# The axial attention stage: both row passes first, values prepared beside the pass before, and all taps of the local convolution on 32 x 32 tiles of TensorE

## What was changed

- The local convolution runs wholly on TensorE, in the linear stage. A tap is a diagonal 32 x 32 matrix; four row groups (32 channels each) times four column groups (four chunks of pixels) make sixteen tiles, and four sets (2 blocks x 2 halves of the image) of 25 taps x 16 matmuls are placed after four of the linear products. ScalarE and VectorE move the sums to a side buffer, 16 transfers a set put them into place.
- Axial passes go rows of block 0, rows of block 1, columns of block 0, columns of block 1. The values of the next pass are turned beside 8 of the 16 items of the pass before, into a second buffer.
- The copies of the turned probabilities go to VectorE, and in the column passes every second one to ScalarE.
- The column copies of queries and keys go from ScalarE to GpSimd; the queries of block 0 get a buffer of their own.
- Product banks are doubled, score banks go from three to two. The row results overwrite V.

```diff
-TAPS_ON_TENSOR = (CENTRE, 2, 7, 17, 22, CENTRE - 1, CENTRE + 1)
-LOCAL_BESIDE_LINEAR = 5
+TAP_ORDER = (CENTRE,) + tuple(t for t in range(LT) if t != CENTRE)
+CHUNKS_AT_ONCE = P // HD
+SETS = CB * NCH // CHUNKS_AT_ONCE
+SET_AFTER = (19, 27, 35, 42)
...
-        self.bias = n.sb("b_local", [P, CB])
-        self.diag = n.sb("w_diagonal", [P, CB, len(TAPS_ON_TENSOR), P])
-        self.ps = n.ps("ps_local", [P, CH])
+        self.bias = n.sb("b_local", [P, CB, HPB])
+        self.eye = n.sb("eye_folded", [P, HD])
+        self.diag = n.sb("w_diagonal", [P, CB, LT, HD])
+        self.stage = n.sb("local_aside", [P, HPB, CH])
+        self.ps = n.ps("ps_local", [P, HPB, CH])
...
+    def diagonals(self, dve):
 
         for b in range(CB):
-            for i, t in enumerate(TAPS_ON_TENSOR):
-                pool.tensor_scalar(self.diag[:, b, i, :], ident[:, :], self.w[:, b, t:t + 1], None,
-                                   ALU.mult).then_inc(self.diag_ready, 1)
-
-    def chunk_on_tensor(self, pe, b, c):
-
-        k = b * NCH + c
+            dve.tensor_tensor(self.diag[:, b, :, :], self.eye[:, :].unsqueeze(1).to_broadcast([P, LT, HD]),
+                              self.w[:, b, :].unsqueeze(2).to_broadcast([P, LT, HD]), ALU.mult).then_inc(self.diag_ready, 1)
+
+    def taps(self, pe, k):
+
+
+
+        b, h = divmod(k, SETS // CB)
         if k == 0:
-            pe.wait_ge(self.diag_ready, CB * len(TAPS_ON_TENSOR))
+            pe.wait_ge(self.diag_ready, CB)
         else:
-            pe.wait_ge(self.begun, k)
-        for i, t in enumerate(TAPS_ON_TENSOR):
-            dy, dx, y0, y1, x0, x1 = tap_area(c, t)
-            mm = pe.matmul(padded(self.ps[:, :], SIDE)[:, y0 - c * ROWS:y1 - c * ROWS, x0:x1], self.diag[:, b, i, :],
-                           padded(self.V_[:, b, :], SIDE)[:, y0 + dy:y1 + dy, x0 + dx:x1 + dx],
-                           start=i == 0, stop=i == len(TAPS_ON_TENSOR) - 1)
+            pe.wait_ge(self.taken_act, HPB // 2 * k)
+            pe.wait_ge(self.taken_dve, HPB // 2 * k)
+        for t in TAP_ORDER:
+            for r in range(HPB):
+                rows = slice(r * HD, (r + 1) * HD)
+                for j in range(CHUNKS_AT_ONCE):
+                    c = h * CHUNKS_AT_ONCE + j
+                    dy, dx, y0, y1, x0, x1 = tap_area(c, t)
+                    mm = pe.matmul(padded(self.ps[j * HD:(j + 1) * HD, r, :], SIDE)[:, y0 - c * ROWS:y1 - c * ROWS, x0:x1],
+                                   self.diag[rows, b, t, :],
+                                   padded(self.V_[rows, b, :], SIDE)[:, y0 + dy:y1 + dy, x0 + dx:x1 + dx],
+                                   start=t == TAP_ORDER[0], stop=t == TAP_ORDER[-1], tile_position=(r * HD, j * HD))
         mm.then_inc(self.summed, 1)
 
-    def begin(self, act, b, c):
-
-        act.wait_ge(self.summed, b * NCH + c + 1)
-        act.activation(self.L[:, b, c * CH:(c + 1) * CH], self.ps[:, :], ACT.Identity,
-                       bias=self.bias[:, b:b + 1]).then_inc(self.begun, 1)
-
-    def steps(self, dve, b, k):
-        for c, t in self.left[b][:k]:
-            dy, dx, y0, y1, x0, x1 = tap_area(c, t)
-            out = padded(self.L[:, b, :], SIDE)[:, y0:y1, x0:x1]
-            src = padded(self.V_[:, b, :], SIDE)[:, y0 + dy:y1 + dy, x0 + dx:x1 + dx]
-            dve.wait_ge(self.begun, b * NCH + c + 1)
-            if self.count > 1:
-                dve.wait_ge(self.done, self.count - 1)
-            dve.scalar_tensor_tensor(out=out, in0=src, scalar=self.w[:, b, t:t + 1], in1=out,
-                                     op0=ALU.mult, op1=ALU.add).then_inc(self.done, 1)
-            self.count += 1
-        del self.left[b][:k]
+    def take_act(self, act, k):
+
+        act.wait_ge(self.summed, k + 1)
+        if k:
+            act.wait_ge(self.placed, 16 * HPB * CHUNKS_AT_ONCE * k)
+        for r in range(HPB // 2):
+            act.activation(self.stage[:, r, :], self.ps[:, r, :], ACT.Identity,
+                           bias=self.bias[:, k // (SETS // CB), r:r + 1]).then_inc(self.taken_act, 1)
+
+    def take_dve(self, dve, k):
+
+        dve.wait_ge(self.summed, k + 1)
+        if k:
+            dve.wait_ge(self.placed, 16 * HPB * CHUNKS_AT_ONCE * k)
+        for r in range(HPB // 2, HPB):
+            dve.tensor_scalar(self.stage[:, r, :], self.ps[:, r, :], self.bias[:, k // (SETS // CB), r:r + 1], None,
+                              ALU.add).then_inc(self.taken_dve, 1)
+
+    def place(self, sp, k):
+
+        b, h = divmod(k, SETS // CB)
+        sp.wait_ge(self.taken_act, HPB // 2 * (k + 1))
+        sp.wait_ge(self.taken_dve, HPB // 2 * (k + 1))
+        for r in range(HPB):
+            for j in range(CHUNKS_AT_ONCE):
+                c = h * CHUNKS_AT_ONCE + j
+                sp.dma_start(self.L[r * HD:(r + 1) * HD, b, c * CH:(c + 1) * CH],
+                             self.stage[j * HD:(j + 1) * HD, r, :]).then_inc(self.placed, 16)
 
...
-        turned_v = n.sb("turned_v", [P, TILES, P])
-        v1 = n.sb("v1", [P, PX])
+        turned_v = n.sb("turned_v", [P, 2, TILES, P])
...
-        SS = 3
+        SS = 2
         ps_s = n.ps("ps_s", [P, SS, CH])
         ps_t = n.ps("ps_t", [P, 2, CH])
-        ps_v = n.ps("ps_v", [P, 2, CH])
+        ps_v = n.ps("ps_v", [P, 2, 2, CH])
 
...
-        passes = [(b, d) for b in range(CB) for d in range(2)]
-        items = [(p, u, j) for p in range(len(passes)) for u in range(UNITS) for j in range(HPB)]
+        passes = [(b, d) for d in range(2) for b in range(CB)]
+        NP = len(passes)
+        items = [(p, u, j) for p in range(NP) for u in range(UNITS) for j in range(HPB)]
         NI = UNITS * HPB
-        queries = (Q[:, 0, :], L[:, 1, :], Q[:, 1, :], K[:, 0, :])
-        keys = (K[:, 0, :], Q[:, 0, :], K[:, 1, :], Q[:, 0, :])
-        needs_permuted = (0, 1, UNITS, 2 * UNITS + 1)
+        N = len(items)
+        GROUPS = TILES // 4
+        GROUP_AT = (3, 5, 6, 8, 9, 11, 12, 14)
+        COPIES = ((Q[:, 0, :], K[:, 0, :]), (K[:, 0, :], Q[:, 1, :]), (Q[:, 1, :], K[:, 1, :]))
+        queries = (Q[:, 0, :], Q[:, 1, :], QT[:, :], K[:, 0, :])
+        keys = (K[:, 0, :], K[:, 1, :], Q[:, 0, :], Q[:, 1, :])
+        copies_needed = (0, 0, 1, 3)
+
+        use_of_v, use_of_item, by = {}, {}, []
+        for g in range(GROUPS):
+            use_of_v[0, g] = len(by)
+            by.append("act" if g % 2 == 0 else "dve")
+        for i in range(N):
+            p = i // NI
+            if p + 1 < NP and i % NI in GROUP_AT:
+                use_of_v[p + 1, GROUP_AT.index(i % NI)] = len(by)
+                by.append("act" if p + 1 == NP - 1 else "dve")
+            use_of_item[i] = len(by)
+            by.append("act" if passes[p][1] == 1 and i % 2 == 1 else "dve")
+
+        def wait_moved(eng, use):
+
+            eng.wait_ge(moved[by[use]], by[:use + 1].count(by[use]))
 
...
+            @block.gpsimd
+            def _(pool):
+                for k, (dst, src) in enumerate(COPIES):
+                    pool.wait_ge(scored, NI if k < 2 else 2 * NI)
+                    if k:
+                        pool.wait_ge(permuted, UNITS * k)
+                    for u in range(UNITS):
+                        pool.tensor_copy(turned_lines(dst)[:, u * UNIT:(u + 1) * UNIT, :],
+                                         padded(src, SIDE).rearrange("p y x -> p x y")[:, u * UNIT:(u + 1) * UNIT, :]
+                                         ).then_inc(permuted, 1)
 
...
                 for i in range(AHEAD):
                     scores(i)
-                for p in range(len(passes)):
-                    turn_v(p)
-                    for i in range(p * NI, (p + 1) * NI):
-                        if i + AHEAD < len(items):
-                            scores(i + AHEAD)
-                        if SECOND_CONV <= i < SECOND_CONV + NCH:
-                            local.chunk_on_tensor(pe, 1, i - SECOND_CONV)
-                        turn(i)
-                        if i > p * NI:
-                            values(i - 1)
-                    values((p + 1) * NI - 1)
+                for g in range(GROUPS):
+                    turn_v(0, g)
+                for i in range(N):
+                    if i + AHEAD < N:
+                        scores(i + AHEAD)
+                    if group_at(i):
+                        turn_v(*group_at(i))
+                    turn(i)
+                    if i:
+                        values(i - 1)
+                values(N - 1)
 
             @block.scalar
             def _(act):
...
+                for g in range(GROUPS):
+                    move_v(0, g)
+                for i in range(N):
+                    exp(i)
+                    if i:
+                        if group_at(i - 1):
+                            move_v(*group_at(i - 1))
+                        move(i - 1)
+                    if i >= 2 and items[i - 1][2] == 0 and passes[items[i - 2][0]][1] == 0:
+                        lines(i - 2)
+                move(N - 1)
 
...
```

(187 more changed lines are left out.)

77 lines of the change are left out of this document (40 added, 37 removed).

## The computation

```python
q = x @ Wq.T + bq
k = (x @ Wk.T + bk) * scaling
v = x @ Wv.T + bv
lepe = lax.conv_general_dilated(v, Wlepe, window_strides=(1, 1), padding=((2, 2), (2, 2)),
                                dimension_numbers=('NHWC', 'HWIO', 'NHWC'), feature_group_count=C) + blepe
...
attn_w = jax.nn.softmax(jnp.einsum('bhqnd,bhknd->bhnqk', qr, kr) + mask_w[None, None], axis=-1)
v1 = jnp.einsum('bhnqk,bhknd->bhqnd', attn_w, vr)
attn_h = jax.nn.softmax(jnp.einsum('bqwnd,bkwnd->bwnqk', qr, kr) + mask_h[None, None], axis=-1)
out = jnp.einsum('bwnqk,bkwnd->bqwnd', attn_h, v1)
out = out.reshape(B, H, W, C) + lepe
return out @ Wo.T + bo
```

## Where the time went without the edit

| | us |
|---|---|
| median of 3 runs | 2793.14 (2792.87 to 2794.56) |
| the profiled execution's own time | 2794.21 |
| its span | 2792.4 |
| PE busy in the span | 2507.9 (90%) |
| DVE busy | 2211.9 (79%) |
| ACT busy | 1664.0 (60%) |
| POOL busy | 284.0 (10%) |

### Its profile

How to read it: one execution, slowest core, us unless ns; L and a number is a source line. 1 busy time by engine, 2 the same in 40 slices (tenths; PEclk the granted TensorE clock), 3 DMA queues, 4 the chain that set the end, 5 groups by cost and what they waited for, 6 DMA issues and landing times. The chain is left out here.

```text
span 2792.4 us, 58552 instructions
## 1 busy us (share of the span) xinstructions
PE 2507.9 (90%) x23290; PEld 1396.3 (50%) x23290; DVE 2211.9 (79%) x2739; ACT 1664.0 (60%) x2583; POOL 284.0 (10%) x319
## 2 busy tenths in 40 slices
PE   6999999499999999999999968659898989879878
PEld 2444444255545555555566635224443734666665
DVE  7999999588888988889888761389999526875885
ACT  3011111299999999999999800345554331886652
POOL 0000000000000000000000000177776210000000
PEclk9999999699999999999999979859999999779867
DMA  5142320510110101010101030599999420000003
GB/s 186 51 147 95 136 88 30 140 63 13 37 35 14 45 7 42 7 42 7 45 4 45 9 127 1 139 403 409 402 405 380 158 80 1 6 2 2 2 2 121
DMA packets 89946, 274.12 MB, mean 98 GB/s; under 512 B 11648, under 2 KB 35472, under 8 KB 85536
## 3 DMA queue, kind: packets, MB, share of 16 engines
q0 software_dynamic: 41760, 151.55, 13.8%
q1 hardware_dynamic: 34440, 97.91, 11.6%
q10 hardware_dynamic: 13504, 21.11, 2.2%
HBM read 232.10 MB, written 38.42 MB: 97 GB/s over the span
## 5 line engine op out<-in xcount | busy, mean ns | idle before, releaser
L988 ACT ACTIVATE att_exp<-att_scores,att_affine_now 128x1368 f32<-128x1368 f32 x771 | 1034.9, 1401 | 13.2 <-PE att_scores L919 12.4
L919 PE MATMUL att_scores<-att_q_stack,att_k_stack 128*32 128x456 f16 x9276 | 820.7, 359 | 26.9 <-DMA att_k_stack<-unit_parts 17.9
L953 PE MATMUL att_pv<-att_exp,att_v_stack 128*32 128x456 f32 x4608 | 773.9, 548 | 0.4 <-issue 0.4
L1050 DVE TENSOR_TENSOR att_exp_sum<-att_exp_sum,att_exp 128x1368 f32<-128x1368 f32 x384 | 607.9, 1583 | 20.0 <-ACT att_exp L988 2.4
L919 PEld LDWEIGHTS att_scores<-att_q_stack,att_k_stack 128*32 128x32 f16 x9276 | 347.1, 96 | 398.0 <-ACT att_exp L988 206.5
L933 PE MATMUL att_pv<-att_exp_sum,att_pick 128*32 128x456 f32 x1158 | 539.6, 548 | 0.0
L402 PE MATMUL conv_pm<-conv_points,conv_w_points 128*128 128x504 f32 (+2 forms) x928 | 396.4, 587 | 0.7 <-ACT conv_stage L492 0.7
L1046 DVE TENSOR_TENSOR att_exp_sum<-att_exp 128x1368 f32<-128x1368 f32 x192 | 303.9, 1583 | 113.5 <-ACT att_exp L988 113.4
L1654 POOL DMA_INDIRECT dcn_gathered<-corner_table,corners_index x288 | 270.4, 939 | 161.4 <-issue 64.7
L402 PEld LDWEIGHTS conv_pm<-conv_points,conv_w_points 128*128 128x128 f32 x928 | 174.7, 190 | 222.4 <-issue 220.8
L1709 DVE SCALAR_TENSOR_TENSOR dcn_ps_v<-dcn_gathered,corners_weight,dcn_ps_v 128x256 f32<-128x256 f32 x576 | 238.4, 481 | 33.9 <-ACT dcn_ps_v L1666 33.9
(11 more groups left out here) (247 smaller groups left out, 2621.6 us busy)
## 6 DMA issues: line engine op xcount, KB each, us to landing
conv_w_even<-in_w_v SPq DMA_DIRECT2D x12, 960.0 KB, 5.3
att_q_stack<-unit_parts SPq DMA_DIRECT2D x36, 256.0 KB, 6.1
att_k_stack<-unit_parts SPq DMA_DIRECT2D x36, 256.0 KB, 7.0
unit_parts<-conv_stage ACTq DMA_DIRECT2D x8, 1024.0 KB, 4.0
corner_table<-off_x_turned SPq DMA_DIRECT2D x32, 256.0 KB, 4.0
conv_w_odd<-in_w_v SPq DMA_DIRECT2D x12, 640.0 KB, 6.5
conv_w_even<-in_w_k SPq DMA_DIRECT2D x12, 384.0 KB, 3.2
att_v_stack<-v_turned SPq DMA_DIRECT2D x9, 512.0 KB, 10.6
```

Of the source, the lines that this page charges most:

```text
L919: mm = pe.matmul(sc[k:k + HD, mt % 2, c, 0:QC], ks[:, s, mt * P + k:mt * P + k + HD], qs[:, s, BEGIN[nb] + c * QC:BEGIN[nb] + (c + 1) * QC ...
L953: mm = pe.matmul(pv[c * HD:(c + 1) * HD, slot, 0:QC], vs[s][:, mt, :], e[:, mt % R, c, :], start=mt == 0, stop=mt == MT - 1)
L988: act.activation(e[:, mt % R, :, :], sc[:, mt % 2, :, 0:QC], ACT.Exp, scale=rate, bias=cur[:, slot, 1:2]).then_inc(exped, 1)
L1050: dve.tensor_tensor(t, t, e[:, at + k, :, :], ALU.add).then_inc(added, 1)
```

## Expected

The prediction took TensorE to bound the linear stage and nothing alone the axial stage. Linear 73 us more and axial 127 less sum to -54, giving 2739 us, range 2695 to 2790.

## Timing with the edit

Run time went down by 2.4%.

The changed kernel takes 2727.68 us, median of four runs (2717.90 to 2731.78), against 2793.01 before: ratio 0.9757, 95% interval 0.9737 to 0.9778, 65 us less. The profiled execution took 2731.78 us, the longest of the four; its span is 2730.0.

The account below looks back on a forecast made before the run.

Parts of the forecast that it names:

- The axial stage: 64 items at 3.8 us, 243 plus 10 us for start and end: 127 us less than about 380.
- The 3.8: Axial stage: time taken per item, given 3.3 us of VectorE, 2.7 plus about 0.5 of ScalarE, 2.9 of TensorE at full clock.
- That the clock would not stay full: Axial stage: at the lower clock TensorE alone needs 4.7 us an item, against 2.9 at full clock.
- bound by nothing alone: Axial stage before the change: 5.9 us an item, alternating between stretches of busy VectorE, busy ScalarE or waiting passes.
- The linear stage: All 25 taps come here: 111 us less the 48 replaced, plus some 10 at the end, 73 us more.
- 35 ns a record: Linear stage: pace taken from the 64*32 tiles for 3200 tap records, 111 us.
- the end of the stage: Linear stage: drain and small transfers at the end add some 10 us.
- The other side: Linear stage: only four of sixteen tiles run together, 342 us of taps, kernel 2970 us; slower was given 0.11.

## Looking back

### Why the prediction was right

The forecast was 2739 us, made of 73 us more in the linear stage and 127 us less in the axial stage. The kernel takes 2727.7. In the profiled execution, the longest of four, the linear stage takes 59 us more, the axial stage 123 less and the output 2.5 more.

**Main cause of the outcome.** The kernel is 65 us faster because the axial stage lost 123 us and the taps moved into the linear stage cost only 59. The axial stage fell from 381 to 258 us because all three engines were unloaded at once; no part of the change brings more than about a third of it. The way from the old to the new kernel in steps, each a run of its own, with the stage read from one trace each:

| kernel | axial stage, us | step |
|---|---|---|
| before | 380.7 | |
| before, VectorE's taps left out | 343.2 | -37.5 |
| and block 1's taps on TensorE left out | 302.4 | -40.8 |
| new kernel, but values turned at the pass starts, copies and moves on ScalarE | 292.1 | -10.3 |
| new kernel | 257.5 | -34.6 |

Taking the 25 taps out of the stage is worth 78 us, 41 of them TensorE's own in the third pass; the medians of the whole kernels give the same, 36 and 42. Since the taps cost 59 us more in the linear stage, moving them is by itself worth only about 20 us of the 65 (an estimate: 78 less 59, and the parts need not add up in another order). Turning values ahead, copying by GpSimd and sharing the moves are worth 35 us together (33 by the medians), of which the turning ahead is 12 to 16 when undone alone. The copies alone made no difference beyond the noise, and the moves were not tried alone. The 10 us between hold what is left: row passes first, the doubled product banks, the buffer for turned queries. These were not separated, and 10 us is less than the 14 by which executions of the new kernel differ, so it is not sure that they are worth anything.

**The axial stage: right in size.** The estimate was 3.8 us for each of 64 items, from 3.3 us of VectorE, 2.7 of ScalarE's exponentials and about 0.5 of its other work, and 2.9 to 4.7 of TensorE by its clock, plus 10 us for start and end. Measured were 257.5 us in all, 4.0 an item, against 253 forecast. VectorE's busy time is 203.8 us or 3.2 an item, ScalarE's 202.9, and TensorE's 225.1 at a granted clock of 0.84 on average. So the work left on each engine was read rightly. The 3.8 itself was not added up; it was picked between the bounds, and that it fits so closely is partly luck. That the clock would not stay full was the right caution: in a stretch at the full clock the items took 3.2 us, in one at 0.64 about 5.

**VectorE's taps had no fixed price.** With 256 additions of their size put into the new kernel's axial stage it took 115 us more (2842.5 us). With all 288 taken from the old kernel, 228 of them from its axial stage, it took 36 us less; VectorE's busy time in the stage rose by 156 us in the one and fell by 130 in the other. In the new kernel with the additions VectorE is busy 359 of 374 us, so nearly all of their time shows. In the old kernel it was busy 289 of 381; without the taps it waited 98.5 us for ScalarE's exponentials in place of 41.9, and TensorE's own taps still filled the third pass. The prediction named the stage as bound by nothing alone and estimated what is left of an item as a whole, so it did not need the price of each part. An estimate made after the result, that VectorE's taps alone would bring 110 us of the stage, was wrong by a factor of three.

**The linear stage: right in mechanism, the term 14 us too large.** The forecast was 111 us for 1600 matmuls on sixteen tiles, 35 ns a record as the small tiles of the axial stage showed, 48 us less for the seven taps that stood there, and 10 us for the end of the stage. Measured: 102.0 us, 31.9 ns a record, 48.5 us replaced, and the pause of TensorE before the axial stage 4.6 us in place of 1.0. So about 9 us of the error are in the taps and 6 in the end. The end was as predicted in kind: the sixteen transfers of the last set are issued over 10.0 us and take 1.4 more to land, but the last five linear products cover most of it and only the tail shows. The 35 ns came from matmuls of 64 columns and were carried over to tiles of 493 columns on average. With half of the columns in 24 of 25 taps the taps still took 87.9 us, 27.5 ns a record, so most of the cost is one of each record. But sixteen tiles of the full width, one record's 0.41 us shared by sixteen, would be 26 ns, and the measured 31.9 are neither figure; that the carried-over 35 came within 10% is partly luck.

**The other side.** The strongest way to be wrong was that only four of the sixteen tiles run together; then the taps would have taken 342 us and the kernel about 2970. One record alone would last 0.41 us (0.43 us for 512 columns, 493 on average), 3200 of them about 1316 us; 102 us is 12.9 times faster. The Trainium skill, page "TensorE: Matmul & The Clock Gate", section "Measured speedup vs the span model", gives 10.6 times for sixteen 32 x 32 tiles; the trace shows somewhat more. The same page of the Trainium skill, in the section "Wait — 56ns, not 53.3ns?", says that matmuls never follow each other closer than about 25 ns; the 27.5 ns of the run with half of the columns agree.

### What to carry to other kernels

In a pipeline of three engines that are all busy 70 to 82% of the time, the price of one engine's work is not its busy time: 228 additions in the stage were worth 36 us where other waits stood behind them, and 256 of the same size cost 115 us where they brought VectorE to 96% busy. Add up what is left on each engine per item and take the largest as a first bound (here TensorE's 225 us for 64 items, 3.5 us each, against 4.0 measured); then look at what a lower TensorE clock makes of it. A depthwise convolution can leave VectorE for TensorE if it is cut into 32 x 32 diagonal tiles in different rows, columns and banks: here 3200 records in 102 us took the place of 196 us of VectorE and about 97 us of full-size matmuls. Count what it costs in the stage that takes it up: 59 us there against 78 saved, so in this order of steps the larger part of the net gain, 35 us of the 65, came from sharing out the rest of the work.

### What the runs showed of the hardware

- GpSimd's copies held up VectorE's division. It has both inputs in SBUF and took 692 ns by the median but up to 2229 ns (mean 777) with GpSimd copying, and at most 694 ns with the copies on ScalarE. The mask's addition, with one input in PSUM, stayed at 688. The timeline of the changed kernel, GpSimd's first four copies and what followed:

```profile
2495.93 8.53 POOL L2086 COPY axial_in_q<-axial_in_k 128x1024 f32<-128x1024 f32 x4 [308.13 <-PE axial_ps_s L2103]
...
2503.37 1.65 DVE L2236 TENSOR_TENSOR axial_e<-axial_e,axial_sum 128x512 f32<-128x512 f32 x1
2504.60 8.42 POOL L2086 COPY axial_in_k<-axial_in_q 128x1024 f32<-128x1024 f32 x4
2504.95 0.68 DVE L2225 TENSOR_TENSOR axial_s<-axial_ps_s,axial_in_mask 128x512 f32<-128x512 f32 x1
...
2507.09 2.23 DVE L2236 TENSOR_TENSOR axial_e<-axial_e,axial_sum 128x512 f32<-128x512 f32 x1
```

  The Trainium skill, page "SBUF — State Buffer", section "Who interferes with whom", describes this as a shared port pair that one of the two holds for its whole instruction, and names the VectorE operations with two SBUF inputs among those that it hits. The trace agrees: a copy on GpSimd lasts 2.1 us, and the six divisions that started while copies ran grew by 0.5 to 1.5 us.
- TensorE's clock in the axial stage differs between executions of the same stage code: 0.84 in 257.5 us, 0.92 in 244.2 us. The changed kernel's four executions spread over 14 us, and the shortest had the highest clock over the whole program (0.951 in 2717.9 us, 0.943 in 2731.8). Those of the kernel before spread over 2 us there and 7 on another chip.
- With 256 additions on VectorE, TensorE's transposes waited 71.5 us for the division in place of 29.5, and the stage's clock was 0.62 in place of 0.84.
